# Routed results of a mixture of experts, added into sums in DRAM instead of gathered by token

## Chip, cores and metric

The kernel runs on one core of a Trainium2 chip. The metric is the time of one execution on the device in microseconds (us); lower is better. Five engines work in parallel, each in the order of its own program, and meet at semaphores: TensorE (PE, matmuls), VectorE (DVE), ScalarE (ACT), GpSimd (POOL), and SyncE (SP), which issues DMAs. GpSimd issues the indirect ones.

## What is computed

Two residual blocks over 2048 rows of 256 numbers: slot attention with a GRU (three rounds), then a mixture of experts, which the change is about. Of the reference, this part matters:

```python
def _swiglu(flat, gate_w, up_w, down_w):
    g = flat @ gate_w.T
    up = flat @ up_w.T
    return jax.nn.silu(g) * up @ down_w.T
...
out = _swiglu(flat, shared_gate, shared_up, shared_down)
logits = flat @ router_w.T
probs = jax.nn.softmax(logits, axis=-1)
top_vals, top_idx = jax.lax.top_k(probs, TOP_K)
top_vals = top_vals / (top_vals.sum(-1, keepdims=True) + 1e-09)
combine = jnp.sum(jax.nn.one_hot(top_idx, E_ROUTED, dtype=flat.dtype) * top_vals[..., None], axis=1)
routed = jnp.zeros_like(flat)
for e in range(E_ROUTED):
    eo = _swiglu(flat, routed_gate[e], routed_up[e], routed_down[e])
    routed = routed + combine[:, e:e + 1] * eo
return (out + routed).reshape(orig_shape)
...
x = x + jnp.tanh(g_ffn[0]) * _L0_ffn_ref(_layernorm(x, axis=-1), ...)
```

H is 256, DFF 1024, there are 7 routed experts and each token takes two of them.

## The kernel before

The attention comes first and takes some 730 us. Then the experts run as 30 **units**. A unit is one expert over one group of token rows: seven shared units of 256 rows in front ("A"), 22 routed units, and one last shared unit ("L"). A routed unit is large (256 rows, "B") or small (128 rows, "S"); their order is `BBS` six times and then four `B`. A unit runs as 8 **steps** (a small one 4), each a slice of the hidden width: on TensorE the gate product, the up product, and the down product of three steps earlier (`LAG`); on ScalarE silu (L1826) and the high half of the hidden values (`hid_hi`, L1804); on VectorE their product with up (`hid`, L1888) and the low half (`hid_lo`, L1854). Every fp32 product is made of three matmuls on high and low halves (L105 to L107). Steps are numbered from 0 over all units: step 28 is in the fourth shared unit, step 48 begins the seventh, step 56 begins the first routed unit.

**Weights.** A unit's weights come in six pieces of 512 KB. SyncE loads a piece into one of three raw buffers (L1343), ScalarE makes its high half (`a_hi`, `b_hi`, L1347), VectorE its low half (`a_lo`, `b_lo`, L1350), which frees the raw buffer. `piece_at` says in which step of which unit a piece is split. The raw buffers lie over the `x` columns of shared units, so loading starts when six of them are through (L1657, 48 up products).

**Routing.** During shared units 2 to 4 VectorE works out, in numbered steps, the softmax of the logits, the best two experts, how many units each expert gets, and the place of each token's two rows in a list ordered by expert (`place_of`, step 31). TensorE counts tokens in step 27. GpSimd then scatters the normalised rows (`xn`) by 32 indirect DMAs of 128 rows into a DRAM tensor, `expert_in` (L2140). SyncE loads a unit's rows from there (`ex_rows`, L1647), the first after all 32 scatters; TensorE transposes them (L1681), ScalarE and VectorE make their high and low halves (`h_hi`, L1817; `h_lo`, L1877).

**Results.** ScalarE takes a routed unit's rows out of PSUM in step 3 of the next unit (`y_rows`, L1811), SyncE stores them to DRAM (`expert_out`, L1651), among the loads of weights. When the last but one unit is stored, GpSimd gathers by 16 indirect DMAs the earlier of each token's two rows (`y_low`, L2133); after the last store, 16 gathers bring the later (`y_high`). VectorE multiplies each by its share and adds it to the residual (L1859, L1864), and SyncE stores each tile of 128 rows (L1670).

SyncE, ScalarE and VectorE run through hand-written lists, so an instruction that waits holds up all that follows it on its engine.

## Time and profile before

| | us |
|---|---|
| median of 3 executions (1271.04 to 1276.38) | 1271.29 |
| the profiled execution | 1271.27 |
| its span in the profile | 1269.5 |
| PE busy | 1201.2 |
| DVE busy | 886.9 |
| ACT busy | 683.0 |
| POOL busy | 216.1 |
| granted TensorE clock, mean | 0.984 of full |

A group row names line, engine, operation, output and inputs, the number of instructions, busy time and mean duration, and the idle time of the engine just before them with what ended it. In rows of order in time the numbers in front are start and duration. A matmul of 256 columns shows 0.28 us though the next one starts 0.12 us after it: matmuls are pipelined. Rows with a `q` after the engine are DMA issues, not busy time.

### The profile page before, as it was taken

What the parts mean: (1) busy time and instruction counts of PE and PEld (TensorE: products, weight loads), DVE (VectorE), ACT (ScalarE), POOL (GpSimd) and SP (SyncE); (2) the same over time, 40 slices, a digit from 0 to 9 for tenths busy, and PEclk for the clock granted to TensorE, in tenths of its full rate; (3) what the DMA queues carried; (4) which work ended last, traced back from release to release, by engine and by line L of the source; (5) the groups of instructions that cost most, each with busy time, mean ns of one, the idle gap of its engine ahead of it and who ended that gap; (6) DMA issues with size and microseconds to landing.
All of it is one profiled execution on the core that took longest, in us unless ns stands there. A gap on an engine that the chain in (4) does not pass through costs nothing.

```text
span 1269.5 us, 19971 instructions
## 1 busy us (share of the span) xinstructions
PE 1201.2 (95%) x7279; PEld 1051.8 (83%) x7279; DVE 886.9 (70%) x1650; ACT 683.0 (54%) x1090; POOL 216.1 (17%) x236
## 2 busy tenths in 40 slices
PE   5999999999999999999999999998999999999991
PEld 3788778887878888787778799998999998999991
DVE  6587754667776566777567774647787787787874
ACT  5676643338664333766543243236676676676750
POOL 3531025300001440000036200270000000000045
PEclk8999999999999999999899999999999999999996
DMA  4200050000000000000220000046677777777745
GB/s 136 91 1 1 1 170 22 1 1 1 1 1 35 1 1 1 1 1 1 100 76 26 1 10 1 26 150 217 198 229 228 230 228 225 223 231 228 242 149 149
DMA packets 57759, 115.18 MB, mean 91 GB/s; under 512 B 6077, under 2 KB 34622, under 8 KB 57662
## 3 DMA queue, kind: packets, MB, share of 16 engines
q1 hardware_dynamic: 53454, 105.50, 26.5%
q0 software_dynamic: 3072, 8.39, 2.1%
q8 instruction: 58, 0.95, 0.3%
q14 instruction: 39, 0.32, 0.1%
q10 hardware_dynamic: 1136, 0.02, 0.0%
HBM read 97.34 MB, written 16.55 MB: 90 GB/s over the span
## 4 chain that ended last, share of the span: by engine, by line
PE 77%; DVE 7%; ACT 5%; POOL 4%; issue 3%; DMA 2%; DVEq 1%; POOLq 0%; SPq 0%; ACTq 0%
PE quad L105 24%; PE quad L106 24%; PE quad L107 24%; POOL expert_in L2140 2%; DMA w_raw<-in_w 1%; DVE ring_lo L1112 1%; POOL y_high L2133 1%; PE quad L848 1%; ACT E L974 1%; PE quad L864 1%; ACT E L980 1%; DVE racc L1122 1%; ACT ring_hi L969 1%; PE quad L1681 1%; DVE b_lo L1350 1%
## 5 line engine op out<-in xcount | busy, mean ns | idle before, releaser
L1826 ACT ACTIVATE act_g<-quad 128x256 f32<-128x256 f32 x216 | 82.4, 382 | 141.4 <-PE quad L107 140.7
L105 PE MATMUL quad<-h_hi,a_hi 128*128 128x256 f32 x480 | 138.3, 288 | 9.5 <-DVE hid L1888 3.1
L106 PE MATMUL quad<-h_hi,a_lo 128*128 128x256 f32 x480 | 135.6, 282 | 0.0
L107 PE MATMUL quad<-h_lo,a_hi 128*128 128x256 f32 x480 | 135.4, 282 | 0.0
L1888 DVE TENSOR_TENSOR hid<-act_g,quad 128x256 f32<-128x256 f32 x216 | 90.4, 418 | 61.7 <-PE quad L107 58.8
L105 PE MATMUL quad<-ring_hi,v_hi 128*128 128x512 f32 (+1 forms) x312 | 126.7, 406 | 4.1 <-DVE ring_lo L1112 3.1
L1112 DVE TENSOR_TENSOR ring_lo<-E,ring_hi 128x512 fp32r<-128x512 f32 (+1 forms) x156 | 108.3, 733 | 26.7 <-ACT ring_hi L969 26.3
L105 PE MATMUL quad<-h_hi,k_hi 128*128 128x512 f32 (+1 forms) x312 | 124.9, 400 | 0.7 <-DVE mx L1092 0.7
L974 ACT ACTIVATE E<-E,neg_max,key_rstd 128x2048 f32<-128x2048 f32 (+1 forms) x39 | 81.9, 2099 | 78.6 <-DVE neg_max L1101 78.6
L106 PE MATMUL quad<-ring_hi,v_lo 128*128 128x512 f32 (+1 forms) x312 | 123.5, 396 | 0.0
L106 PE MATMUL quad<-h_hi,k_lo 128*128 128x512 f32 (+1 forms) x312 | 123.3, 395 | 0.0
L107 PE MATMUL quad<-ring_lo,v_hi 128*128 128x512 f32 (+1 forms) x312 | 123.2, 395 | 0.0
L107 PE MATMUL quad<-h_lo,k_hi 128*128 128x512 f32 (+1 forms) x312 | 122.3, 392 | 0.0
L1092 DVE CUSTOM_DVE_ANT_0 E<-quad,rstd_all 128x1024 f32<-128x1024 f32 (+1 forms) x78 | 94.5, 1223 | 27.4 <-PE quad L107 15.7
L969 ACT ACTIVATE ring_hi<-E 128x512 fp32r<-128x512 f32 (+1 forms) x156 | 92.3, 624 | 32.4 <-PE quad L107 31.1
L1350 DVE TENSOR_TENSOR b_lo<-w_raw,b_hi 128x1024 fp32r<-128x1024 f32 x72 | 88.1, 1224 | 29.9 <-ACT b_hi L1347 29.6
L1309 POOL TENSOR_TENSOR u_lo<-u_f,u_hi 128x512 fp32r<-128x512 f32 x24 | 39.0, 1647 | 397.2 <-ACT u_hi L985 397.2
L105 PEld LDWEIGHTS quad<-h_hi,a_hi 128*128 128x128 f32 x480 | 91.6, 191 | 12.2 <-issue 6.2
L1350 DVE TENSOR_TENSOR a_lo<-w_raw,a_hi 128x1024 fp32r<-128x1024 f32 x66 | 80.7, 1223 | 18.8 <-ACT a_hi L1347 18.3
L1347 ACT ACTIVATE b_hi<-w_raw 128x1024 fp32r<-128x1024 f32 x72 | 76.1, 1057 | 30.3 <-DMA w_raw<-in_w 30.3
L106 PEld LDWEIGHTS quad<-h_hi,a_lo 128*128 128x128 f32 x480 | 91.7, 191 | 0.0
L107 PEld LDWEIGHTS quad<-h_lo,a_hi 128*128 128x128 f32 x480 | 91.6, 191 | 0.0
(277 smaller groups left out, 3272.0 us busy)
## 6 DMA issues: line engine op xcount, KB each, us to landing
w_raw<-in_w SPq DMA_DIRECT2D x138, 512.0 KB, 4.5
expert_in<-zeros SPq DMA_DIRECT2D x2, 2432.0 KB, 16.0
ex_rows<-expert_in SPq DMA_DIRECT2D x17, 256.0 KB, 4.6
expert_out<-y_rows SPq DMA_DIRECT2D x16, 256.0 KB, 3.9
racc<-rinv SPq DMA_DIRECT2D x12, 256.0 KB, 3.8
a_raw<-in_w SPq DMA_DIRECT2D x6, 512.0 KB, 5.1
x_rows<-in_x SPq DMA_DIRECT2D x4, 512.0 KB, 7.7
ctx_rows<-in_ctx SPq DMA_DIRECT2D x3, 512.0 KB, 9.5
```

The lines of the kernel that those rows point to most:

```text
L105: nc.tensor.matmul(dst, w_hi, m_hi, start=start, stop=False)
L106: nc.tensor.matmul(dst, w_lo, m_hi, start=False, stop=False)
L107: return nc.tensor.matmul(dst, w_hi, m_lo, start=False, stop=stop)
L969: nc.scalar.activation(ring_hi[0:r, n % RING, :], piece(t, c, r), ACT.Copy).then_inc(hi_done, 1)
L974: nc.scalar.activation(tile_of(t, r), tile_of(t, r), ACT.Exp, bias=neg_max[0:r, p:p + 1], scale=g.key_rstd[0:r, t:t + 1], accum_out=zsum[0 ...
L1092: nc.vector.tensor_tensor_reduce(out=E[0:r, :, slot, :], in0=quad[0:r, 2 * h:2 * h + 2, :], in1=rstd_all[0:r, 2 * h * CW:(2 * h + 2) * CW] ...
L1112: nc.vector.tensor_tensor(ring_lo[0:r, n % RING, :], piece(t, c, r), ring_hi[0:r, n % RING, :].bitcast(F32), ALU.subtract).then_inc(lo_don ...
L1309: ins = nc.gpsimd.tensor_tensor(u_lo[c][:, e, :], u_f[c % 2][:, e, :], u_hi[c][:, e, :].bitcast(F32), ALU.subtract)
L1347: nc.scalar.activation(g.w_hi[w][m][:, cols], raw, ACT.Copy).then_inc(g.w_hi_done, 1)
L1350: nc.vector.tensor_tensor(g.w_lo[w][m][:, cols], raw, g.w_hi[w][m][:, cols].bitcast(F32), ALU.subtract).then_inc(g.w_split[k], 1)
L1826: nc.scalar.activation(act_g[:, k % HIDDEN], gates[:, k % 2, :], ACT.Silu).then_inc(act_done, 1)
L1888: nc.vector.tensor_tensor(hid[:, k % HIDDEN], act_g[:, k % HIDDEN], gates[:, 2 + k % 2, :], ALU.mult).then_inc(hid_done, 1)
```

## The change

- **Results.** Rows in `expert_in` have 258 numbers: the row, then the token's number (counted from 1) and its share. When a unit's rows have arrived, VectorE reads these two (`places_of`) and makes a target row and a share. ScalarE multiplies by the share while it takes the results out of PSUM, and GpSimd adds each tile of 128 rows by one indirect DMA into a DRAM tensor of sums, one row per token (an empty place has token number 0 and goes to a row behind the 2048). The adds of a unit wait for those of the unit before, and so does `y_rows`. At the end SyncE loads the sums in four DMAs, and VectorE adds them in four instructions. SyncE stores the result in five DMAs, not 16.
- **Scatters.** Since the share is part of the row, the 16 scatters of each token's earlier place go first; VectorE then, in step 42, writes the other shares into `xn`, and the other 16 follow.
- **Routing** runs from step 15 to 29, not 16 to 35, and in fewer instructions in several parts.
- **Weights.** There are four raw buffers. They lie over the columns of the first four shared units, so loading starts after 32 up products. A routed unit's columns lie over those of the fifth and sixth.
- **Rows.** A unit's rows are loaded ahead of its first weight piece, not behind its second; behind a small unit they are transposed and split one step earlier. The last shared unit uses the columns that the layer norm has left, and needs no transposes.

```diff
-RAW = 3
+RAW = 4
...
-        g.in_dram = nc.dram_tensor("expert_in", (PLACES, D), F32).ap()
-        g.out_dram = nc.dram_tensor("expert_out", (PLACES, D), F32).ap()
+        g.in_dram = nc.dram_tensor("expert_in", (FILLED, ROW), F32).ap()
+        g.sums = nc.dram_tensor("routed", (S + P, D), F32).ap()
...
+                for h in range(DH):
+                    sp.dma_start(g.sums[0:S, h * P:(h + 1) * P].rearrange("(t p) d -> p t d", p=P),
+                                 g.zeros[:, 0:P].unsqueeze(1).broadcast_to([P, NT, P])).then_inc(g.cleared, 16)
...
+def columns_at(u):
+
+    if KINDS[u] in "BS":
+        return X_AT + u % 2 * UW
+    return (u if u < HEAD else S // UW - UNITS + u) * UW
...
         def load_rows(u):
             if u >= HEAD + 2:
-                sp.wait_ge(x_cols_pe, u - 1)
+                sp.wait_ge(meta_done, u - 1 - HEAD)
             if u == HEAD:
                 sp.wait_ge(scattered, 16 * 2 * NT)
...
         sp.wait_ge(units_known, 1)
-        sp.wait_ge(up_pe, (HEAD - 1) * FT)
-        for u in range(HEAD - 1, UNITS - 1):
+        sp.wait_ge(up_pe, X_AT // UW * FT)
+        for u in range(HEAD - 1, END):
             e = sp.value_load(g.expert_of[0:1, u + 1 - HEAD:u + 2 - HEAD], min_val=0, max_val=ROUTED)
             for i in range(PIECES):
+                if i == (4 if u + 1 == HEAD else 0) and u + 1 < END:
+                    load_rows(u + 1)
                 weight_piece(nc, a, sp, "load", g, u + 1, i, e)
-                if i == 4 and u > HEAD:
-                    store_rows(u - 1)
-                if i == (3 if u + 1 == HEAD else 1):
-                    load_rows(u + 1)
-        store_rows(UNITS - 2)
...
+        sp.wait_ge(added, 16 * tiles_up_to(END))
+        for c in range(NC):
+            sp.dma_start(routed[:, c * TPC:(c + 1) * TPC, :], g.sums[c * CW:(c + 1) * CW, :].rearrange(
+                "(t p) d -> p t d", p=P)).then_inc(routed_here[c], 16)
...
-            if f == (2 if small(k) else 5) and HEAD <= u + 1 < UNITS:
+            if f == (1 if small(k) else 5) and HEAD <= u + 1 < END:
                 x_transposes(u + 1)
...
             act.wait_ge(down_pe, FIRST[u + 1])
-            act.wait_ge(stored, u * 16)
-            nc.scalar.activation(flat(y_rows[:, 0:n]), outs[:, u % 2, 0:n * D], ACT.Copy).then_inc(y_rows_done, 1)
+            act.wait_ge(meta_done, u - HEAD + 1)
+            if u > HEAD:
+                act.wait_ge(added, 16 * tiles_up_to(u))
+            for i in range(tiles_of(u)):
+                ins = nc.scalar.activation(y_rows[:, i, :], outs[:, u % 2, i * D:(i + 1) * D], ACT.Copy,
+                                           scale=share_of[:, u % 4, i:i + 1])
+            ins.then_inc(y_rows_done, 1)
...
+        def places_of(u):
+
+            n, at = tiles_of(u), u % 4
+            no = x_rows[:, u % 2, 0:n, D]
+            nc.vector.scalar_tensor_tensor(of_place[:, at, 0:n], no, 0.0, nobody[:].broadcast_to([P, n]),
+                                           ALU.is_equal, ALU.mult)
+            nc.vector.tensor_copy(share_of[:, at, 0:n], x_rows[:, u % 2, 0:n, D + 1])
+            dve.drain()
+            nc.vector.scalar_tensor_tensor(target[:, at, 0:n], of_place[:, at, 0:n], -1.0, no, ALU.add, ALU.add
+                                           ).then_inc(meta_done, 1)
...
+            if k == 42:
+                dve.wait_ge(scattered, 16 * NT)
+                nc.vector.tensor_copy(g.xn[:, :, D + 1], g.share[:, 1, :]).then_inc(high_shares, 1)
...
+        def add_rows(u):
+
+            pool.wait_ge(y_rows_done, u + 1)
+            if u > HEAD:
+                pool.wait_ge(added, 16 * tiles_up_to(u))
+            for i in range(tiles_of(u)):
+                nc.gpsimd.indirect_dma_start(
+                    g.sums[:, :], bass.IndirectOffsetOnAxis(ap=target[:, u % 4, i:i + 1], axis=0), y_rows[:, i, :], None,
+                    compute_op=ALU.add).then_inc(added, 16)
...
-        for i in range(2 * NT):
+        pool.wait_ge(low_shares, 1)
+        for i in range(NT):
             scatter(i)
-        for t in range(NT):
-            gather(y_low, 0, t, got_low)
-        for t in range(NT):
-            gather(y_high, 1, t, got_high)
+        pool.wait_ge(high_shares, 1)
+        for i in range(NT, 2 * NT):
+            scatter(i)
+        for u in range(HEAD, END):
+            add_rows(u)
```

The end of GpSimd's program, before:

```order
L2140 DMA expert_in<-xn,place_of 5120x256 x32
L2133 DMA y_low<-expert_out,place_of 128x256 x16
L2133 DMA y_high<-expert_out,place_of 128x256 x16
```

and now (`routed` are the sums, `target` the rows to add to):

```order
L2182 DMA expert_in<-xn,place_of 4864x258 x32
L2175 DMA routed<-y_rows,target 2176x256 x38
```

The 32 gathers at the end are gone, and 38 adds stand in their place, spread over the units.

ScalarE in the last two steps of the first small unit, before (`act_g` is silu, `h_hi` the high half of the next unit's rows, `hid_hi<-quad` that of hidden values turned on TensorE):

```order
L1826 ACTIVATE act_g<-quad 128x256
L1347 ACTIVATE a_hi_112<-w_raw_160 128x1024
L1804 ACTIVATE hid_hi<-quad 128x256
L1826 ACTIVATE act_g<-quad 128x256
L1811 ACTIVATE y_rows<-quad 128x512
L1817 ACTIVATE h_hi<-quad 128x2x256
L1347 ACTIVATE a_hi_112<-w_raw_158 128x1024
L1804 ACTIVATE hid_hi<-quad 128x256
```

and now:

```order
L1852 ACTIVATE act_g<-quad 128x256
L1843 ACTIVATE h_hi<-quad 128x2x256
L1365 ACTIVATE a_hi_112<-w_raw_158 128x1024
L1826 ACTIVATE hid_hi<-quad 128x256
L1852 ACTIVATE act_g<-quad 128x256
L1835 ACTIVATE y_rows<-quad,share_of 128x256 x2
L1365 ACTIVATE a_hi_112<-w_raw_159 128x1024
L1826 ACTIVATE hid_hi<-quad 128x256
```

`h_hi` has moved ahead of the third weight piece of the small unit, `y_rows` is two instructions, and the pieces come from four raw buffers in turn.

SyncE at the weights of the first routed unit, before:

```order
L1343 DMA w_raw_158<-in_w 128x1024
L1647 DMA ex_rows<-expert_in 128x2x256
L1343 ISA
L1343 DMA w_raw_159<-in_w 128x1024
L1343 ISA
L1343 DMA w_raw_160<-in_w 128x1024
```

and now:

```order
L1361 DMA w_raw_161<-in_w 128x1024
L1671 DMA ex_rows<-expert_in 128x2x258
L1361 ISA
L1361 DMA w_raw_158<-in_w 128x1024
L1361 ISA
L1361 DMA w_raw_159<-in_w 128x1024
```

In both the rows stand behind the fourth piece and ahead of the fifth; the fourth goes to a buffer of its own now.

## Rows read from the trace of the kernel before

**Rows 1.** The page: busy time of TensorE; weight split on VectorE and ScalarE.
```profile
PE 1201.2 (95%) x7279; PEld 1051.8 (83%) x7279; DVE 886.9 (70%) x1650; ACT 683.0 (54%) x1090; POOL 216.1 (17%) x236
...
L1350 DVE TENSOR_TENSOR b_lo<-w_raw,b_hi 128x1024 fp32r<-128x1024 f32 x72 | 88.1, 1224 | 29.9 <-ACT b_hi L1347 29.6
...
L1347 ACT ACTIVATE b_hi<-w_raw 128x1024 fp32r<-128x1024 f32 x72 | 76.1, 1057 | 30.3 <-DMA w_raw<-in_w 30.3
```
**Rows 2.** Windows at the end: stretch, busy per engine, clock, DMA share, GB/s.
```profile
1244.00:1252.00 8.00, 0.00 (x0) 0.00 (x0) 2.58 (x7) 0.00 (x0) 6.03 (x6) 0.67 0.46 128
```
**Rows 3.** Waits of TensorE from 800 us on: total, times, longest.
```profile
PE quad L105 <- DVE h_lo L1877: 7.0, 8, 1.3
...
PE quad L1738 <- DVE hid_lo L1854: 3.0, 6, 0.7
PE quad L105 <- DVE a_lo L1350: 2.5, 3, 1.0
PE quad L105 <- DVE b_lo L1350: 2.4, 3, 1.0
```
**Rows 4.** Silu of steps 28, 42, 43 and 56 in order of time.
```profile
801.55 0.39 ACT L1826 ACTIVATE act_g<-quad 128x256 f32<-128x256 f32 x1 [5.46 <-PE quad L107]
...
834.74 0.39 ACT L1826 ACTIVATE act_g<-quad 128x256 f32<-128x256 f32 x1 [1.46 <-PE quad L107]
...
836.89 0.39 ACT L1826 ACTIVATE act_g<-quad 128x256 f32<-128x256 f32 x1 [1.46 <-PE quad L107]
...
871.92 0.39 ACT L1826 ACTIVATE act_g<-quad 128x256 f32<-128x256 f32 x1 [1.54 <-PE quad L107]
```
**Rows 5.** The end in order of time: last unit's rows, last gather, last shared addition.
```profile
1232.29 0.59 ACT L1811 ACTIVATE y_rows<-quad 128x512 f32<-128x512 f32 x1
...
1261.15 0.95 POOL L2133 DMA_INDIRECT y_high<-expert_out,place_of  x1 [0.30 <-issue]
...
1265.51 0.75 DVE L1871 SCALAR_TENSOR_TENSOR x1b<-quad,tg_f,x1b 128x512 f32<-128x512 f32 x1
```
**Rows 6.** Chain of waits: the first scatter, and the last one with its landing.
```profile
816.52 1.24 POOL expert_in L2140
...
857.03 3.24 DMA expert_in<-xn,place_of
```
**Rows 7.** DMA issues: count, size, median us from issue to landing.
```profile
w_raw<-in_w SPq DMA_DIRECT2D x138, 512.0 KB, 4.5
...
ex_rows<-expert_in SPq DMA_DIRECT2D x17, 256.0 KB, 4.6
expert_out<-y_rows SPq DMA_DIRECT2D x16, 256.0 KB, 3.9
...
expert_in<-xn,place_of POOLq DMA_INDIRECT x32, 2.5
```
**Rows 8.** Windows: a stretch full of loads, and one at the end.
```profile
8.00:12.00 4.00, 3.91 (x16) 2.77 (x16) 3.19 (x15) 1.03 (x4) 2.54 (x2) 1.00 1.07 343
...
1260.00:1264.00 4.00, 0.00 (x0) 0.00 (x0) 1.22 (x4) 0.00 (x0) 1.80 (x2) 0.50 0.71 203
```
**Rows 9.** Routing on VectorE in order of time.
```profile
803.49 1.85 DVE L2022 SCALAR_TENSOR_TENSOR units<-quad,units 128x7 f32<-128x7 f32 x8
...
809.66 1.35 DVE L2060 TENSOR_TENSOR after<-after 128x2 f32<-128x2 f32 x6
...
815.38 0.26 DVE L2096 TENSOR_TENSOR place_of<-spot 128x16 uint32<-128x16 f32 x2
```
**Rows 10.** Around the third small unit's end, in order of time.
```profile
1008.18 0.39 ACT L1826 ACTIVATE act_g<-quad 128x256 f32<-128x256 f32 x1 [1.04 <-PE quad L107]
...
1009.41 1.07 ACT L1347 ACTIVATE a_hi<-w_raw 128x1024 fp32r<-128x1024 f32 x1
...
1012.49 0.35 PE L105 MATMUL quad<-h_hi,a_hi 128*128 128x256 f32 x1 [0.94 <-DVE a_lo L1350]
...
1019.73 0.38 ACT L1811 ACTIVATE y_rows<-quad 128x256 f32<-128x256 f32 x1
```

More of the change, by code:

```diff
@@ L1622, in small, with tiles_up_to @@
         return KINDS[STEP[k][0]] == "S"
-    def weights_of(u):
-        return 0 if u < HEAD else u % 2
     def tiles_of(u):
         return 1 if KINDS[u] == "S" else TPU
+    def tiles_up_to(u):
+        return sum(tiles_of(v) for v in range(HEAD, u))
     def rows(dram, u):
@@ new lines, in sync @@
+        for c in range(NC):
+            sp.dma_start(routed[:, c * TPC:(c + 1) * TPC, :], g.sums[c * CW:(c + 1) * CW, :].rearrange(
+                "(t p) d -> p t d", p=P)).then_inc(routed_here[c], 16)
+        for first, last in ((0, TPC), (TPC, 2 * TPC), (2 * TPC, 3 * TPC), (3 * TPC, NT - TPU), (NT - TPU, NT)):
+            if last < NT:
+                sp.wait_ge(res_done, -(-last // TPC))
+            else:
+                sp.wait_ge(y_added, HEAD + TAIL)
+            sp.dma_start(out[first * P:last * P, :].rearrange("(t p) d -> p t d", p=P), hand.x1_tiles(first, last)
+                         ).then_inc(result_stored, 16)
@@ L1838, in step @@
                 hand.high_columns(act, (k - 8) // 2)
-            if f == (3 if small(k) else 6) and HEAD <= u + 1 < UNITS:
+            if f == (2 if small(k) else 6) and HEAD <= u + 1 < END:
                 x_high(u + 1)
@@ L1889, in step @@
                                     ).then_inc(hid_done, 1)
-            if f == (3 if small(k) else 6) and HEAD <= u + 1 < UNITS:
+            if f == (2 if small(k) else 6) and HEAD <= u + 1 < END:
                 x_low(u + 1)
+                places_of(u + 1)
             if k and not small(k - 1):
@@ L2055, in units_up_to @@
         def units_up_to():
-            nc.vector.tensor_copy(after[:], units[:])
+            each = units[:, :, 0:ROUTED].unsqueeze(2).broadcast_to([P, 2, ROUTED, ROUTED])
+            nc.vector.tensor_tensor(sums[:], up_to[:].unsqueeze(1).broadcast_to([P, 2, ROUTED, ROUTED]), each, ALU.mult)
             dve.drain()
-            for e in range(1, ROUTED):
-                nc.vector.tensor_tensor(after[:, :, e:e + 1], after[:, :, e - 1:e], after[:, :, e:e + 1], ALU.add)
-                dve.drain()
+            nc.vector.reduce_sum(after[:, :, 0:ROUTED], sums[:], AX.X)
+            dve.drain()
         def first_places():
```

280 lines of the change are left out of this document (139 added, 141 removed).

## The prediction

> **What bounds the kernel now.** I read the page's engine table first: TensorE is busy in 1201.2 of 1269.5 us [rows 1]. A gain must come from the places where TensorE stands still. The windows over the end show the largest: from 1244 on it runs nothing, while GpSimd gathers and results are stored [rows 2]. The waits of TensorE from 800 us on show the second: small pieces on `h_lo`, on split weights and on `hid_lo` [rows 3]. The third lies before the first routed unit, and the silu activations, one per step, show it. An undisturbed step there takes 2.15 us (834.74 to 836.89). Steps 28 to 42 (801.55 to 834.74) took 33.2 us where 30.1 are due, and steps 42 to 56 (to 871.92) took 37.2 where 30.5 are due with one set of transposes [rows 4].
>
> **The end, the largest term.** The rows of the last routed unit leave PSUM at 1232.29 + 0.59 = 1232.9; the span ends at 1269.5, so 36.6 us follow. They hold a store, the `y_high` gathers on GpSimd until 1261.15 + 0.95, their landing, and two additions and a store around the last shared addition at 1265.51 [rows 5]. The change takes all gathers away. In their place, counted from 1232.9:
> - two indirect adds. The scatters started every (857.03 - 816.52)/31 = 1.31 us, and the last landed 3.24 us after its start [rows 6]. No row shows an accumulating transfer. From below it is a scatter, 2.5 us to landing; from above a load of rows and then a store of rows, 4.6 + 3.9 = 8.5 [rows 7]. I take 4.0, near the scatter. The second is issued at +1.5 and landed at +5.5.
> - four loads of 512 KB: the first lands after 4.5 us as the weights do [rows 7], the others 1.6 us apart at the 343 GB/s of a full window [rows 8]: +10.1, 11.7, 13.3, 14.9.
> - VectorE is free when TensorE ends, at +11 at the latest. It adds four chunks at 1.22 us each (the weight split has that shape [rows 1]), the last one from +14.9 to +16.1. Then a drain and the last shared addition, 0.75 [rows 5]: +17.2. The earlier stores go beside this. The last store, 0.4 to issue and some 2 us to land: +19.7.
>
> 36.6 - 19.7 = 16.9 us gained. Bounds: an add at 2.5 us gives +18, an add at 8.5 us with loads at the 203 GB/s that the end shows now [rows 8] gives +28: 8 to 19 us gained.
>
> The Trainium skill, DMA: Bandwidth & Descriptors (Rules for kernel authors), says that an accumulating DMA reads its destination and writes it later, so each must be waited for before the next touches the same bytes. By that the landing is a round trip longer than a scatter's, near the upper bound, and the sum would be 4.5 us smaller.
>
> **Before the first routed unit.** `place_of` is ready at 815.38 + 0.26, and the scatters start at 816.52 [rows 6, 9]. In the new order the token count stands at step 23, not 27, so `units_each` starts 4 x 2.15 = 8.6 us earlier, at 794.9. From there to `place_of` took 12.1 us. Seven of the eight comparisons become three instructions (1.85 us for eight), the six running sums (1.35) two, which saves some 2 us, and a shared addition of 0.75 moves in [rows 5, 9]: places at about 804.5. But the scatters now wait for the shares as well: ten small instructions at 0.23, three copies and the two products of step 28, 3.5 us: 808. This work puts VectorE at most 3 us behind at step 29. TensorE needs the product of two steps back, 4.3 us, so the 3.1 us that steps 28 to 42 lose now should go, and step 42 comes at 831.6, not 834.7.
>
> The 16 low scatters land at 808 + 15 x 1.31 + 3.2 = 831. The high shares are written in VectorE's step 42, at 833.3, so the wait that the change adds there costs nothing, by 2 us. Queued behind it on VectorE would be the step's `hid_lo` and all later products. The 16 high scatters then land at 833.6 + 19.6 + 3.2 = 856.4, the old ones at 860.3 [rows 6]. What follows is as before: SyncE issues the row load and weight pieces 4 and 5 only then, and ScalarE, in order, stands at piece 4 in step 52. From the landing to step 56 it took 871.92 - 860.27 = 11.6 us, so step 56 comes at 868.0. Gain 3.9 us. The early load of pieces 0 to 3 is worth nothing more: the stall behind it, the scatters, is late next. Bounds: 0 (shares at 812, so that step 42 waits) and 7 (high scatters straight behind the low ones).
>
> **The routed stage.** The three kinds of stall sum to 7.0 on `h_lo` in eight waits, 4.9 on weights, 3.0 on `hid_lo` [rows 3], 15 us over six small units. One of these shows the order behind them: ScalarE in the last step of the small unit does silu (1008.18), `y_rows`, `h_hi` and only at 1009.41 weight piece 3, 1.07; after its split on VectorE TensorE resumes at 1012.49, 4.3 us after that silu, having waited 0.94, and before that some 0.88 on `h_lo`, the mean of eight [rows 3, 10]. The change moves transposes and `h_hi` one step forward, so the stall on `h_lo` goes. The other grows instead: piece 3 now stands behind silu (0.28) and two copies (0.3 each: one shows 0.38 with the overlap) and ends at +1.95, then `hid_hi` 0.4, `hid_lo` 0.35 and the split 1.23: +3.95. So 0.35 us are gained, not 1.8. The `hid_lo` stalls come from ScalarE standing before a load (30.3 us of its time on `b_hi` alone, nearly all hidden [rows 1]). The fourth raw buffer lets a load start four steps ahead, 8.6 us against a landing of 4.5, and removes them, 3.0 us, or 0.5 each. Six times 0.85 is 5.1 us less about 0.4 for a load that is still late; with the transposes that the last unit no longer needs, 0.44, again 5.1 us. Bounds: all stalls gone, 15; and -3, from the three small instructions per unit on VectorE (22 x 0.7 us, which the spare 0.3 us per step and the steps without a split hide but for a part).
>
> New waits: before each `y_rows` ScalarE waits for the adds of the unit before. Behind it stand `hid_hi`, weight pieces and silu, and TensorE after two steps. The tightest pair is a large unit and then a small one, `y_rows` in the silu step of 1008.18 and at 1019.73 [rows 10]: 11.3 us, less 0.35 of stall, 0.6 of copy and 1.4 of issue. A landing of up to 8.9 us is hidden; between large units, eight steps apart, up to 15.
>
> **Sum.** 16.9 + 3.9 + 5.1 = 25.9 us. The profiled execution took 1271.27 us with a span of 1269.5, and the median is 1271.29, so 1271.3 - 25.9 = 1245.4: I say 1245. Earlier stages stay: the zeroing of the sums, 2 MB more, runs beside TensorE long before its first use, and 13 tiny memsets on VectorE cost 0.4 us at most.
>
> **Rivals.**
> - Slower adds, read and then write: landing near 8.5, the small units still just covered, the end 4.5 less: 1250. For it: a destination must be read; against it: only 128 KB each.
> - Four buffers and earlier rows remove all stalls of the small units, 15.5 in place of 5.1: 1235. For it: TensorE's wait rows name nothing else; against it: ScalarE's order around 1009.
> - Nothing is won at the scatters: the shares come late, step 42 waits, and step 56 stays: 1249 to 1250.
> - The change works at the end alone: 1254.
> - The other side: the adds land so late that they bind. From 8.9 us on ScalarE holds TensorE six times, from 15 us at each of the 16 large units, and the end grows by the same. A landing of L costs (L - 4) + 6 (L - 8.9); at L = 11.9 that eats the 25.9 us, and at L = 14 it is 10 + 31 = 41, so 1286. Against it: both halves of such a transfer together show 8.5 us [rows 7]; for it: DMA carries weights through the whole stage.
>
> **How the numbers follow.** Forecast (1240 to 1249, its own range) 0.52; slow adds 0.14; all stalls gone 0.12; nothing at the scatters 0.10; the end alone 0.06; binding adds 0.04; 0.02 for near no change. For 8 in 10 I go from 1236 to 1255, which leaves out the binding adds and the ends of the rest. Below 0.5% (6.4 us) a measurement can't tell from no change: faster 0.94, same 0.02, slower 0.04.
>
> **What would show it.** In the changed profile: no gathers on GpSimd; the last add landed some 4 us after its issue; TensorE idle some 9 us at the end; the last high scatter landed 24 us after step 42's product; nearly no wait on `h_lo` at the small units, but one of about 1.6 us on split weights behind each; ScalarE never waiting for an add. I am wrong if adds land beyond 9 us, if the weight waits of TensorE vanish in the routed stage, or if the four loads of the sums take over 12 us.

## The result and the profile after

| | median us | runs | profiled execution | its span | TensorE busy |
|---|---|---|---|---|---|
| before | 1273.84 | 1271.04 to 1276.75, 4 | 1271.27 | 1269.5 | 1201.2 |
| after | 1260.87 | 1257.97 to 1263.32, 4 | 1258.77 | 1257.0 | 1210.9 |

The changed kernel is faster, by a ratio of 0.9904 with an interval of 0.988 to 0.9929. The forecast was 1245, with 1236 to 1255 for 8 in 10: the sign was right and about half of the gain is missing. Between the two profiled executions it is 12.5 us where the sum said 25.9.

The silu of step 8 starts at 744.90 before and 744.89 after, so up to there nothing differs. From there the kernel can be cut at silu rows. Each number below is the difference of two such rows (the last one ends with the span). Step 209 is the second step of the last unit.

| stretch | before | after | difference | predicted |
|---|---|---|---|---|
| step 8 to 28 | 56.6 | 65.3 | +8.7 | 0 |
| 28 to 42 | 33.2 | 30.7 | -2.5 | -3.1 |
| 42 to 56 | 37.2 | 37.6 | +0.4 | -0.8 |
| 56 to 209 | 356.0 | 352.9 | -3.1 | -5.1 |
| 209 to the end | 41.6 | 25.7 | -15.9 | -16.9 |

The largest miss stands in a stretch for which the prediction had no term at all. Windows of the changed kernel over it (stretch, TensorE busy and instructions, granted clock, DMA share, GB/s):

```profile
760.00:765.00 5.00, 5.00 (x46) 1.00 0.00 0
765.00:770.00 5.00, 5.00 (x32) 0.67 0.00 0
770.00:775.00 5.00, 5.00 (x26) 0.50 0.01 3
775.00:780.00 5.00, 5.00 (x24) 0.50 0.00 0
780.00:785.00 5.00, 5.00 (x30) 0.62 0.00 0
```

TensorE is busy all the time, with about half the instructions: its granted clock is 0.50, the 1.2 GHz level. The silu rows of steps 15 to 18 in the timeline of ScalarE show what that costs:

```profile
762.51 0.39 ACT L1852 ACTIVATE act_g<-quad 128x256 f32<-128x256 f32 x1 [0.54 <-PE quad L110]
769.32 0.38 ACT L1852 ACTIVATE act_g<-quad 128x256 f32<-128x256 f32 x1 [6.12 <-PE quad L110]
779.99 0.38 ACT L1852 ACTIVATE act_g<-quad 128x256 f32<-128x256 f32 x1 [9.98 <-PE quad L110]
783.83 0.38 ACT L1852 ACTIVATE act_g<-quad 128x256 f32<-128x256 f32 x1 [3.15 <-PE quad L110]
```

The steps take 6.8, 10.7 and 3.8 us. The four chunks of logits lie here, two at the end of step 15 and two at the end of step 16; before they lay one per step in steps 16 to 19, a step with one took 3.93 us and the clock was 1.00. A chunk is 16 small matmuls, so a step with two has 32. Step 23 of the changed kernel is at 794.60 and before at 786.82, 7.8 us; the rest of the 8.7 is mostly TensorE's wait for `taken` (0.6, below), ahead of the token count.

The waits of TensorE between 795 and 1240 (total, times, longest), to be held against [rows 3]:

```profile
PE quad L108 <- DVE b_lo L1368: 5.4, 3, 1.8
PE quad L108 <- DVE a_lo L1368: 5.4, 3, 1.8
PE quad L1702 <- DMA ex_rows<-expert_in: 4.2, 1, 4.2
PE quad L1800 <- DVE taken L2026: 0.6, 1, 0.6
```

The waits on `h_lo` (7.0) and `hid_lo` (3.0) are gone. Those on split weights have grown from 4.9 to 10.8, one of 1.8 behind each of the six small units. 4.2 us go to the rows of the first routed unit; before it was 1.8:

```profile
PE quad L1681 <- DMA ex_rows<-expert_in: 1.8, 1, 1.8
```

The last two links of the chain of waits ahead of it in the changed kernel are the last scatter's landing and that load:

```profile
864.60 2.53 DMA expert_in<-xn,place_of
867.14 2.72 DMA ex_rows<-expert_in
```

Behind that wait the clock falls again, which it does not in the kernel before. A window of the changed kernel, then of the one before:

```profile
870.00:874.00 4.00, 4.00 (x19) 0.50 0.94 326
```

```profile
870.00:874.00 4.00, 3.11 (x27) 1.00 0.72 241
```

By the silu rows this cost little, since other work fills the same time. From the last scatter's landing to step 56 it is 11.3 us in the changed kernel and 11.6 before. It is 11.2 in e5_raw3, whose clock is at half for 3.4 us there instead of 6.8, and 11.0 in e8_memset, where it stays at 1.00.

The end, from the timelines of GpSimd, SyncE and VectorE, answers to [rows 2, 5]:

```profile
1236.98 1.55 POOL L2175 DMA_INDIRECT routed<-y_rows,target  x1 [13.42 <-ACT y_rows L1835]
1238.84 1.75 POOL L2175 DMA_INDIRECT routed<-y_rows,target  x1 [0.30 <-issue]
...
1242.75 2.03 SPq L1684 DMA_DIRECT2D routed_here<-routed  x4
...
1246.76 1.23 DVE L1886 TENSOR_TENSOR x1a<-x1a,routed_here 128x1024 f32<-128x1024 f32 x1 [0.73 <-DMA routed_here<-routed]
...
1252.61 0.75 DVE L1892 SCALAR_TENSOR_TENSOR x1b<-quad,tg_f,x1b 128x512 f32<-128x512 f32 x1
```

The last unit's rows are ready at 1236.7 (1235.87 + 0.83), and 20.3 us follow, where 36.6 followed before: 16.3 us gained.

In the page the adds stand as the first row, and in the list of DMA issues (median us from issue to landing) as the second:

```profile
L2175 POOL DMA_INDIRECT routed<-y_rows,target x38 | 64.8, 1704 | 310.3 <-ACT y_rows L1835 305.4
...
routed<-y_rows,target POOLq DMA_INDIRECT x38, 6.0
```

### The profile page after: what moved, and what is told of

It reads as the page before. It is cut to its first block, busy times and chain, and to the rows that moved or that the text cites. A ratio compares the mean times of both kernels' runs of the same rounds, so it can differ in the third digit from the quotient of the medians.

```text
span 1257.0 us, 19975 instructions
## 1 busy us (share of the span) xinstructions
PE 1210.9 (96%) x7275; PEld 1064.8 (85%) x7275; DVE 882.4 (70%) x1643; ACT 684.1 (54%) x1105; POOL 250.9 (20%) x244
## 4 chain that ended last, share of the span: by engine, by line
PE 80%; DVE 7%; ACT 5%; issue 3%; DMA 2%; POOL 2%; DVEq 1%; SPq 0%; POOLq 0%; ACTq 0%
PE quad L108 25%; PE quad L109 24%; PE quad L110 24%; POOL expert_in L2182 1%; DVE ring_lo L1115 1%; PE quad L851 1%; ACT E L977 1%; PE quad L867 1%; ACT E L983 1%; DVE racc L1125 1%; ACT ring_hi L972 1%; PE quad L1702 1%; DMA x_rows<-in_x 1%; DMA routed<-y_rows,target 1%; DMA routed_here<-routed 1%
## 5 line engine op out<-in xcount | busy, mean ns | idle before, releaser
L2175 POOL DMA_INDIRECT routed<-y_rows,target x38 | 64.8, 1704 | 310.3 <-ACT y_rows L1835 305.4
L1115 DVE TENSOR_TENSOR ring_lo<-E,ring_hi 128x512 fp32r<-128x512 f32 (+1 forms) x156 | 108.2, 733 | 26.0 <-ACT ring_hi L972 25.7
L1368 DVE TENSOR_TENSOR b_lo<-w_raw,b_hi 128x1024 fp32r<-128x1024 f32 x72 | 88.0, 1223 | 19.6 <-ACT b_hi L1365 19.5
L108 PEld LDWEIGHTS quad<-h_hi,a_hi 128*128 128x128 f32 x480 | 94.3, 196 | 6.8 <-issue 5.9
## 6 DMA issues: line engine op xcount, KB each, us to landing
expert_in<-zeros SPq DMA_DIRECT2D x2, 2451.0 KB, 25.6
```

The lines of the kernel that those rows point to most:

```text
L108: nc.tensor.matmul(dst, w_hi, m_hi, start=start, stop=False)
L1115: nc.vector.tensor_tensor(ring_lo[0:r, n % RING, :], piece(t, c, r), ring_hi[0:r, n % RING, :].bitcast(F32), ALU.subtract).then_inc(lo_don ...
L1368: nc.vector.tensor_tensor(g.w_lo[w][m][:, cols], raw, g.w_hi[w][m][:, cols].bitcast(F32), ALU.subtract).then_inc(g.w_split[k], 1)
L2175: nc.gpsimd.indirect_dma_start(g.sums[:, :], bass.IndirectOffsetOnAxis(ap=target[:, u % 4, i:i + 1], axis=0), y_rows[:, i, :], None, compu ...
```

## The experiments

All twelve kernels were timed in three rounds beside the kernel before, in three groups: the kernel before had medians of 1270.99 (with e1_spread, e2_before_pairs, e3_boundary and e5_raw3), 1271.64 (with e3a_act, e4_rows_last, e6_all and e7_plain_adds) and 1274.75 us (with the other four). So between groups the ratios compare better than the medians. Executions of one kernel differ by up to 9 us (the kernel before: 1267.67 to 1276.41 in one group). Part of that lies ahead of the change: over the profiled executions, step 8 starts anywhere from 743.3 to 748.0. So beside the median stands the profiled execution's distance from the silu of step 8 to its end. It was 524.6 before and 512.1 after.

| kernel | median us | ratio to before, interval | 8 to 28 | 28 to 42 | 42 to 56 | 56 to 209 | 209 to end | 8 to end |
|---|---|---|---|---|---|---|---|---|
| after | 1260.87 | 0.9904 (0.988 to 0.9929) | 65.3 | 30.7 | 37.6 | 352.9 | 25.7 | 512.1 |
| e1_spread | 1257.95 | 0.9887 (0.9846 to 0.9928) | 56.8 | 30.4 | 38.4 | 356.2 | 25.8 | 507.5 |
| e2_before_pairs | 1275.77 | 1.0036 (1.0015 to 1.0057) | 64.5 | 33.2 | 36.5 | 358.6 | 41.6 | 534.4 |
| e9_apart | 1260.98 | 0.9894 (0.987 to 0.9918) | 63.4 | 30.7 | 37.6 | 356.0 | 25.7 | 513.3 |
| e8_memset | 1255.91 | 0.9855 (0.9835 to 0.9876) | 65.3 | 30.7 | 34.6 | 353.4 | 26.1 | 510.0 |
| e4_rows_last | 1262.00 | 0.9915 (0.9892 to 0.9937) | 61.9 | 30.7 | 38.2 | 356.4 | 25.8 | 513.0 |
| e3_boundary | 1248.27 | 0.981 (0.9773 to 0.9847) | 65.3 | 30.7 | 37.7 | 343.1 | 25.9 | 502.7 |
| e3a_act | 1257.73 | 0.9892 (0.9857 to 0.9927) | 63.8 | 30.7 | 37.5 | 353.4 | 26.1 | 511.4 |
| e3b_dve | 1250.52 | 0.9811 (0.9789 to 0.9834) | 65.3 | 30.7 | 37.7 | 346.3 | 25.6 | 505.7 |
| e5_raw3 | 1260.30 | 0.9897 (0.9862 to 0.9931) | 60.6 | 30.7 | 37.4 | 359.1 | 25.8 | 513.5 |
| e7_plain_adds | 1258.84 | 0.9893 (0.9862 to 0.9925) | 65.3 | 30.7 | 38.0 | 352.8 | 23.8 | 510.6 |
| e10_two | 1244.81 | 0.9763 (0.9737 to 0.9788) | 56.9 | 30.3 | 38.9 | 343.4 | 25.7 | 495.2 |
| e6_all | 1242.92 | 0.9763 (0.9741 to 0.9786) | 56.9 | 30.3 | 39.5 | 343.6 | 25.6 | 495.8 |

**The logits.** Theory: two chunks per step lower TensorE's clock. Rival: the chunks cost that much wherever they stand. One kernel takes the pairs out of the changed kernel, one puts them into the kernel before, one keeps the pairs but sets a step's `up` and `down` matmuls between their halves.

e1_spread, on the changed kernel (and the token count and routing two steps later):

```
-            if k in (15, 16):
-                hand.logits(pe, 2 * k - 30)
-                hand.logits(pe, 2 * k - 29)
+            if 15 <= k < 15 + NC:
+                hand.logits(pe, k - 15)
```

> The changed kernel with the logits of one chunk in each of steps 15 to 18 (as in the kernel before, one step earlier) and the whole routing chain two steps later; nothing else. Theory (clock): in the changed kernel the granted TensorE clock is 0.50 from 767 to 783 us, where two chunks of logits of 16 and 8 columns run back to back twice, and that costs 7.8 us by step 23. Spread, the clock stays at 1.00, steps 15 to 18 take 3.9 us each, and step 28 comes at about 801.6 instead of 810.2. The shares come two steps later, which gives back 1 to 2 us at the scatters: span 1257.0 to about 1250, ratio to the kernel before about 0.984. Rival (waits): TensorE is held by data, since the logits wait for the last low columns of step 14; then spreading moves nothing by more than 1 us, and the span stays at 1256 to 1258.

e2_before_pairs, on the kernel before:

```
-            if 16 <= k < 16 + NC:
-                hand.logits(pe, k - 16)
+            if k in (16, 17):
+                hand.logits(pe, 2 * k - 32)
+                hand.logits(pe, 2 * k - 31)
```

> The kernel before with one edit: its four chunks of logits run two each in steps 16 and 17, not one each in steps 16 to 19; nothing else moves. Theory (clock): the granted clock falls to its half within these steps and the kernel before loses what the changed one lost, 6 to 8 us up to step 22; less may reach the end, since the first routed unit waits for the scatters: 1271.3 to about 1278, ratio 1.005. Rival (the fall has to do with the earlier place, beside the layer norm's last transposes, or with data waits): clock 1.00, ratio 1.000.

e9_apart, on the changed kernel:

```
             up_or_gate(k, k % 2, 0).then_inc(gate_pe, 1)
             ...
+            if k in (15, 16):
+                hand.logits(pe, 2 * k - 30)
             up_or_gate(k, 2 + k % 2, 1).then_inc(up_pe, 1)
             ...
             if k in (15, 16):
-                hand.logits(pe, 2 * k - 30)
                 hand.logits(pe, 2 * k - 29)
```

> The changed kernel's two chunks of logits per step, but with a step's matmuls of `up` and `down` between them (one chunk ahead of `up`, one at the end of the step). If what lowers TensorE's clock is the row of 64 small matmuls without a dense one between: clock 1.00 from 760 to 795 as with one chunk per step, steps 16 to 18 some 5 to 8 us shorter in sum than 6.8, 10.7 and 3.8 us, total 1253 to 1256. If it is the number of them within two steps, wherever they stand: the fall as in the changed kernel, total 1258 to 1262.

Windows with the chunks spread (e1_spread):

```profile
765.00:790.00 25.00, 25.00 (x216) 1.00 0.00 1
```

with the pairs in the kernel before (e2_before_pairs):

```profile
765.00:770.00 5.00, 5.00 (x39) 0.82 0.00 0
770.00:785.00 15.00, 15.00 (x73) 0.50 0.00 1
```

and with the pairs pulled apart (e9_apart):

```profile
770.00:775.00 5.00, 5.00 (x33) 0.71 0.01 3
775.00:780.00 5.00, 5.00 (x26) 0.50 0.00 0
780.00:785.00 5.00, 5.00 (x35) 0.77 0.00 0
```

Spread, the clock stays at 1.00 and the stretch from step 8 to 28 is back at 56.8, 8.5 us shorter. The pairs cost the kernel before 7.9 us in the same stretch (64.5 to 56.6), and its steps 17 to 19 take 6.90, 10.66 and 3.84 us, the changed kernel's own figures. So the theory holds for the place; why the clock falls under these matmuls isn't shown. Dense matmuls between the two chunks of a step did not keep the clock up: 6.90, 9.48 and 3.05 us. The 63.4 us of that stretch are no gain either, for the price of the pairs varies by execution. In the eight profiles with the changed kernel's code there, the stretch from step 8 to 28 is 65.3 us where step 8 came at 744.89 or earlier, and 63.8, 61.9 and 60.6 us where it came at 745.56, 747.46 and 747.76; e9_apart, at 746.45, stands in the row. In the two shortest the clock was back at 1.00 for a while between the two steps (e4_rows_last):

```profile
774.00:776.00 2.00, 2.00 (x20) 1.00 0.03 8
```

So against the 56.8 us of the spread kernel the pairs cost 3.8 to 8.5 us. Of the 8.5 us in the changed kernel's own profile 7.8 stand ahead of step 23, and 0.6 are the wait for `taken`, which e1_spread hasn't either.

The whole of e1_spread is only some 3 us faster than the changed kernel by the medians, less than the 8.5 of that stretch, and e2_before_pairs is 4.8 us slower than the kernel before. The routed stage of e1_spread took 3.3 us more in the profiled execution than the changed kernel's. The clock falls there too, behind small units, and that makes the step 5.4 to 5.9 us long instead of 4.4:

```profile
1056.00:1066.00 10.00, 8.19 (x57) 0.83 0.87 238
```

By the length of that step it fell behind four of the six small units in e1_spread, e4_rows_last and e9_apart, behind five in e5_raw3, and behind two in the changed kernel, e3a_act, e7_plain_adds and e8_memset. The stages' code is the same in most of these. In the profiles where it fell four or five times, step 8 came at 746.45 or later; where it fell twice, at 745.56 or earlier. The kernel before with its logits in pairs has it too (e2_before_pairs: 5.0 to 5.2 us in four places where 3.0 to 3.6 stood), 2.6 us of its loss. Why the two go together wasn't found. A fall costs 1.5 us each time: where the silu row shows less, the step behind is longer by the rest (5.39 and 2.69 us, or 5.95 and 2.04, where 4.4 and 2.1 stand without). So the profile of one execution can be off by 1.5 us per such step.

**The step behind a small unit.** In the changed kernel ScalarE does `y_rows` (0.83) ahead of weight piece 3, and VectorE stands at a `hid_lo` ahead of the weight's split:

```profile
922.59 0.42 DVE L1880 TENSOR_TENSOR hid_lo<-quad,hid_hi 128x256 fp32r<-128x256 f32 x1 [0.70 <-ACT hid_hi L1826]
922.93 1.21 DVE L1368 TENSOR_TENSOR a_lo<-w_raw,a_hi 128x1024 fp32r<-128x1024 f32 x1
...
924.29 0.36 PE L108 MATMUL quad<-h_hi,a_hi 128*128 128x256 f32 x1 [1.81 <-DVE a_lo L1368]
```

The `hid_lo` waits for ScalarE's `hid_hi`, which stands behind the weight piece; the split queued behind it could have run then. e3_boundary changes both orders. ScalarE's half (e3a_act is this alone):

```
-            if f == LAG and HEAD < u <= END:
+            if f == LAG and HEAD < u <= END and not small(k):
                 take_y_rows(u - 1)
             ...
             if piece_at(u, f):
                 weight_piece(nc, a, act, "high", g, *piece_at(u, f))
+            if f == LAG and HEAD < u <= END and small(k):
+                take_y_rows(u - 1)
```

VectorE's half (e3b_dve is this alone):

```
-            if k >= 2 and small(k - 2):
+            late = f == 0 and k >= 2 and small(k - 2)
+            if k >= 2 and small(k - 2) and not late:
                 low(k - 2)
             if k and piece_at(*STEP[k - 1]):
                 weight_piece(nc, a, dve, "low", g, *piece_at(*STEP[k - 1]))
+            if late:
+                low(k - 2)
```

> The changed kernel with two swaps at the end of each small unit: in its last step ScalarE makes the high half of the fourth weight piece ahead of the copies of y_rows, and in the step after VectorE makes that piece's low half ahead of the low half of the hidden values. Theory (order): the wait of TensorE on a_lo and b_lo, 10.8 us in six, is this order alone; with the piece done 0.6 us and 0.75 us earlier the wait falls to under 0.4 each, and the two half-clock spells behind the longest (windows 965 to 975 and 1160 to 1170, clock 0.83 and 0.87), some 3 us, go too: span 1257.0 to about 1245, ratio 0.980. Rival (loads): the pieces come late from DRAM; then the waits stay near 1.8 us each and the span at 1256.

> The ScalarE half of the boundary edit alone: its fourth weight piece ahead of the rows of results in a small unit's last step; VectorE as in the changed kernel. If ScalarE is what TensorE waits for there: the step behind a small unit 3.3 us as with both, total 1248 to 1250. If VectorE's order is (the low half of hidden ahead of the low half of the piece): 4.4 us as in the changed kernel, total 1256 to 1261. Between the two if both engines hold it in a row.

> The VectorE half of the boundary edit alone: in the first step behind a small unit the low half of the weight piece goes ahead of the low half of hidden of two steps before; ScalarE as in the changed kernel. ScalarE's half alone left the step at 4.4 us (1257.7). If VectorE's order alone held it: 3.3 us, total 1247 to 1250 as with both. If each hides the other's: 4.4 us again and 1256 to 1261, only both together help. In between, 3.6 to 4 us: 1251 to 1255.

The same place in e3_boundary:

```profile
921.06 1.22 DVE L1368 TENSOR_TENSOR a_lo<-w_raw,a_hi 128x1024 fp32r<-128x1024 f32 x1
922.20 0.42 DVE L1882 TENSOR_TENSOR hid_lo<-quad,hid_hi 128x256 fp32r<-128x256 f32 x1
```

Counted from the silu of the step (922.57 in the changed kernel, 921.83 here), the split starts 1.13 us earlier. The step takes 3.23 to 3.30 us at all six places instead of 4.32 to 5.85, and the stage 343.1 us instead of 352.9. With VectorE's half alone it is 3.8 us and 346.3; with ScalarE's alone 4.33 to 4.41, with two of the clock's falls as in the changed kernel, and 353.4. VectorE's order is what held TensorE, and once it is mended ScalarE's brings another 0.5 us per small unit. Of the 9.8 us of the stage some 6.7 are the shorter steps (six times 1.1), and 2.9 are the two falls, which went as well. The clock fell behind no small unit in e3_boundary, e3b_dve, e6_all and e10_two, whose stalls there are 0.7 or 1.2 us, nor in the kernel before; but in e2_before_pairs, whose longest stalls there are 1.0 us, it fell behind four: a wait of 0.8 us on `h_lo` and one of 1.0 on split weights 2 us later stand ahead of it, and the same two stand in the kernel before, where it didn't fall. So a short stall is no safeguard by itself.

**The scatters.** Three of the 16 high scatters take twice as long as the others. GpSimd in the changed kernel:

```profile
854.21 0.96 POOL L2182 DMA_INDIRECT expert_in<-xn,place_of  x1 [0.30 <-issue]
855.47 1.99 POOL L2182 DMA_INDIRECT expert_in<-xn,place_of  x1 [0.30 <-issue]
857.76 1.85 POOL L2182 DMA_INDIRECT expert_in<-xn,place_of  x1 [0.30 <-issue]
859.91 1.84 POOL L2182 DMA_INDIRECT expert_in<-xn,place_of  x1 [0.30 <-issue]
862.06 0.96 POOL L2182 DMA_INDIRECT expert_in<-xn,place_of  x1 [0.30 <-issue]
```

and VectorE:

```profile
855.40 1.23 DVE L1368 TENSOR_TENSOR b_lo<-w_raw,b_hi 128x1024 fp32r<-128x1024 f32 x1 [0.19 <-ACT b_hi L1365]
...
857.55 1.23 DVE L1368 TENSOR_TENSOR b_lo<-w_raw,b_hi 128x1024 fp32r<-128x1024 f32 x1 [0.18 <-ACT b_hi L1365]
...
859.70 1.23 DVE L1368 TENSOR_TENSOR b_lo<-w_raw,b_hi 128x1024 fp32r<-128x1024 f32 x1 [0.18 <-ACT b_hi L1365]
...
862.23 1.22 DVE L1368 TENSOR_TENSOR b_lo<-w_raw,b_hi 128x1024 fp32r<-128x1024 f32 x1
```

Each long one begins inside a subtraction, and ends 0.83 us after it (855.40 + 1.23 + 0.83 = 857.46 = 855.47 + 1.99, and likewise the other two). The one at 862.06 began before its subtraction and took 0.96. e8_memset puts something else in VectorE's place, for the first routed unit alone:

```
+        if u == HEAD:
+            nc.vector.memset(g.w_lo[w][m][:, cols].bitcast(F32), 0.0).then_inc(g.w_split[k], 1)
+            return
         nc.vector.tensor_tensor(g.w_lo[w][m][:, cols], raw, g.w_hi[w][m][:, cols].bitcast(F32), ALU.subtract
```

> VectorE fills the low halves of the first routed unit's weights with zeros (a memset with no operand read) in place of the subtractions of 1.23 us; its output is a little less exact for that. If VectorE's subtractions hold up POOL's issues: the three scatters that took 1.84 to 1.99 us take 0.96, the last is issued 2.8 us earlier beside step 50 (7 us or less behind it), step 56 is 2 to 3 us earlier, total 1256 to 1259. If the long issues have another cause (the weights' transfers in those microseconds): three of 1.8 us and more remain, total 1259 to 1262.

VectorE and then GpSimd in it:

```profile
857.13 0.91 DVE L1369 MEMSET b_lo<- 128x1024 f32 x1 [0.43 <-ACT b_hi L1365]
859.28 0.91 DVE L1369 MEMSET b_lo<- 128x1024 f32 x1 [0.43 <-ACT b_hi L1365]
```

```profile
857.32 0.96 POOL L2185 DMA_INDIRECT expert_in<-xn,place_of  x1 [0.30 <-issue]
858.58 1.09 POOL L2185 DMA_INDIRECT expert_in<-xn,place_of  x1 [0.30 <-issue]
859.98 0.96 POOL L2185 DMA_INDIRECT expert_in<-xn,place_of  x1 [0.30 <-issue]
```

The issues at 857.32 and 859.98 begin inside a fill and take 0.96. The one at 858.58 takes 1.09: it begins inside a `hid_lo` of 858.43, a subtraction of the same kind of 0.42 us, and it too ends 0.83 us after that. From step 42 to the last issue it is 21.1 us instead of 23.8, and to step 56 it is 34.6 instead of 37.6. So it is the subtraction that holds GpSimd, at a price of 2.7 us, all of it on the path. The memset is 0.3 us shorter than the subtraction too, and the clock did not fall behind the wait for the rows (1.4 us here, 4.2 in the changed kernel), so the 0.3 us beyond 2.7 may be either. By the Trainium skill, SBUF — State Buffer (Who interferes with whom), a VectorE instruction with two inputs in SBUF contends with a GpSimd instruction that reads SBUF, and one with at most one such input, outside the faster modes, does not; the trace agrees for the two kinds seen here, 1.84 to 1.99 us against 0.96.

e4_rows_last changes SyncE's queue there, since ScalarE had waited 8.99 us for weight piece 4, loaded only behind the rows:

```
             for i in range(PIECES):
-                if i == (4 if u + 1 == HEAD else 0) and u + 1 < END:
+                if i == 0 and HEAD < u + 1 < END:
                     load_rows(u + 1)
                 weight_piece(nc, a, sp, "load", g, u + 1, i, e)
+            if u + 1 == HEAD:
+                load_rows(u + 1)
```

> Only the order of SP's queue ahead of the first routed unit: its last two weight pieces ahead of its rows. ScalarE's wait of 8.99 us on w_raw goes, step 53's silu moves up by about 8 us; TensorE still waits 4 to 5 us for the rows. If ScalarE's wait also held step 56: step 56 1 to 2 us earlier, total 1257 to 1260. If the landing of the last scatter alone sets it: step 56 as before, 1260 to 1261.

ScalarE's wait went as intended, and step 56 came no earlier: 38.2 us from step 42 instead of 37.6. VectorE now has two more subtractions around the last scatters, and a fourth scatter takes 1.49 us, so that its landing came 0.6 us later. From that landing to step 56 it is 11.3 us in both. The path here is the landing of the last scatter, then the rows, then TensorE, which worked without a stop from 870.0 to step 56, for some 5.6 us of it at half clock (windows 868 to 876). That is 2.8 us of matmuls at full clock, an estimate, so what the order would bring without the fall isn't shown.

**The fourth buffer.** e5_raw3 is the changed kernel with `RAW = 3`.

> The changed kernel with three raw weight buffers instead of four. Theory: the fourth buffer removed only the stalls on hid_lo and the late loads, 3.0 us of TensorE waits in the kernel before; with three they come back, ScalarE waits again some 30 us on loads in the routed stage, nearly all hidden, and the span grows by 2 to 4 us, to about 1260. Rival (the buffers carry the routed stage's gain or more): 8 us or more; or nothing at all (under 1 us) if it was the stores among SyncE's loads that made them late.

1260.3 against 1260.87: no difference that can be measured in the whole. TensorE's waits on `hid_lo` stay gone with three buffers, and `h_lo` shows 1.5 us in two. The stage is 359.1, with five falls of the clock where the changed kernel's profile has two; less 1.5 us for each fall, with the step behind it, it is 1.4 us longer than the changed kernel's, about those two waits. The prediction had put 3.0 us on this buffer; what removed the waits on `hid_lo` is another part of the change, which of them wasn't tried.

**The adds.** e7_plain_adds leaves the `compute_op=ALU.add` out, so its rows replace what stands there and the sums are missing.

> The 38 indirect DMAs write their rows and don't add (so the output lacks the sums of the tokens that have two routed experts). It measures the price of adding: landing of one 4 us or less instead of 6.0 (median), issue on POOL near 1.0 instead of 1.55. If the adds' traffic slows the routed stage: that stage 2 us or more shorter than 352.9 and the tail 1 to 2 shorter, total 1256 to 1258. If they are hidden and only the last landing counts: the stage as it is, total 1259 to 1261.

GpSimd at the end, then the page's row for landing:

```profile
1237.09 0.96 POOL L2175 DMA_INDIRECT routed<-y_rows,target  x1 [14.01 <-ACT y_rows L1835]
1238.35 0.96 POOL L2175 DMA_INDIRECT routed<-y_rows,target  x1 [0.31 <-issue]
...
routed<-y_rows,target POOLq DMA_INDIRECT x38, 4.9
```

Adding costs 0.6 us of issue on GpSimd (0.96 against 1.55) and 1.1 us of landing (4.9 against 6.0 in the median). The last one landed 2.4 us after its issue (the loads start at 1240.77) instead of 3.9. The routed stage is the same, 352.8 against 352.9, and the end 1.9 us shorter: that is all that adding costs this kernel.

**Together.** e6_all is e1_spread, e3_boundary and e4_rows_last in one; e10_two leaves e4_rows_last out.

> Three edits on the changed kernel: the logits one chunk per step, ScalarE's and VectorE's weight pieces ahead of the other work in the step behind a small unit, and the first routed unit's last two weight pieces loaded ahead of its rows. If the places found so far are separate and add: 1248.3 (with the two boundary edits) less 3 to 8 us for the logits at full clock, less 1 to 2 for the piece of which ScalarE waited 9 us: 1238 to 1244 us, clock 1.00 from 760 to 855, no fall in the routed stage. If what the logits lose is given back elsewhere (the scatters' landing holds the first routed unit whatever the clock was before): 1246 to 1249.

> One chunk of logits per step and both halves of the boundary edit, without the third edit (SP's order ahead of the first routed unit), which alone gave 1262.0. All three together gave 1242.9. If the third does nothing: 1241 to 1244. If it costs, since VectorE's two more weight splits lengthen two more scatters (four long issues with all three edits, 3 without it in the changed kernel, 2 with the logits spread): 1239 to 1241. If it brings 1 to 2 us: 1244 to 1246.

Windows of e6_all over the logits and behind a small unit:

```profile
760.00:795.00 35.00, 35.00 (x300) 1.00 0.00 1
915.00:925.00 10.00, 9.31 (x79) 1.00 0.92 250
```

The gains add: 495.8 and 495.2 us from step 8 to the end, 16 to 17 less than the changed kernel, 8.4 of it at the logits and 9.3 to 9.5 in the routed stage, less 1.3 to 1.9 given back from step 42 to 56. The shares come two steps later in these kernels, so the low scatters land later, and VectorE waits for them in step 42: 1.6 us in both, 1.7 in e1_spread, none in the changed kernel. The first high scatter then starts 3.6 us after step 42 instead of 1.9. This is e1_spread's:

```profile
838.33 1.20 POOL L2181 DMA_INDIRECT expert_in<-xn,place_of  x1 [2.24 <-DVE xn L1974]
```

TensorE waits for the rows 7.3 us in e6_all, 5.6 in e10_two and 4.2 in the changed kernel. The order of SyncE's queue shows nothing in the time, by 1242.92 against 1244.81 with ranges that overlap. In the profiles it moves two things against each other: the last scatter lands 1.6 us later after step 42 (29.2 against 27.6), and step 56 follows 1.0 us sooner after that (10.3 against 11.3).

In the shorter stage the adds begin to be felt. ScalarE, which waits for none in the changed kernel, waits for one three times in e3_boundary and e6_all and four times in e10_two, by at most 0.8 us. By the medians e10_two and e6_all are 16 and 18 us faster than the changed kernel, and 30 and 29 faster than the kernel before timed beside them.

## Why the prediction was wrong

By its own steps, in order:

- **The end: right.** Predicted 19.7 us from the last unit's rows to the end, measured 20.3. The adds landed at +6.0 (predicted +5.5), the last of them 3.9 us after its issue (4.0). The last shared addition ended at +16.7 (17.2), and the gain was 16.3 us (16.9).
- **Before the first routed unit, up to step 28: the step that failed.** The prediction took the token count at step 23 as "4 x 2.15 = 8.6 us earlier" and let every step ahead of it stand at its old time. It read [rows 4] from step 28 on, where the change had only removed stalls, and never priced the edit that made the earlier count possible, the chunks of logits two per step. That edit held the clock at half for about 17 us (3.3, 5, 5 and 3.8 by the four windows) and cost 7.8 us up to step 23, shown by undoing it and by doing it to the kernel before, 7.8 us there as well. The earlier count added a wait of 0.6 on `taken`, so the stretch lost 8.7 us, two thirds of the 13.4 that are missing. The size is that of this execution: the same pairs cost 3.8 to 8.5 us by execution.
- **From step 28 to the scatters: right, but on a late clock.** 2.5 of the 3.1 us of stalls went. The first scatter came at 817.43, 7.3 us after step 28; predicted were 6.5. The prediction's own terms don't add up to that: 794.9 + 12.1 - 2 + 0.75 is 805.8, not 804.5, and with the 3.5 us behind it 7.7. As the 16 low scatters still landed before step 42, nothing hung on it.
- **The scatters and the first routed unit: mis-sized by 1.2 us.** From step 42 to 56 the sum said 36.4 and it was 37.6. "The 16 high scatters then land at 833.6 + 19.6 + 3.2" counted all of them 1.31 us apart, as [rows 6] had them; three took 1.84 to 1.99 beside weight splits. From the first high issue to the last it was 21.9 us where the sum had 19.6, less 0.7 for a landing of 2.5 us where it had 3.2, and 0.3 less from there to step 56. The trace of before had one such case that the prediction passed over: the issue at 854.05 took 1.41, and ends 0.83 us after the split of 853.39. That "the early load of pieces 0 to 3 is worth nothing more" held. The splits stand among the last scatters because these pieces come early: before, the first of them waited for its piece until 853.39, 18.7 us after step 42, and now it begins 14.6 us after (read from the two traces, not tried). The prediction also had no clock fall behind a longer wait for the rows; it hardly counted here.
- **The routed stage: right in mechanism, 2.0 us short.** The waits on `h_lo` and `hid_lo` went, and one on split weights of 1.8 us stands behind each small unit (predicted 1.6). Missing was that two of them drop the clock, at 1.5 us each: these 2.9 us are more than what is missing. The reason given for `hid_lo`, the fourth buffer, was wrong; three buffers do as well. The sum had the order right (`hid_hi`, `hid_lo`, then the split), but put it on ScalarE, where the weight piece stands behind the copies. Changing that order alone brought nothing; changing VectorE's alone brought 0.6 us per small unit, besides the falls.
- **The adds never bound.** ScalarE waited for none; landing was 3.6 to 8.1 us against the 8.9 that the closest pair allows. The cited rule on accumulating transfers was a rival at 1250; its direction is shown (1.1 to 1.5 us over a plain scatter), and its 4.5 us did not come.

None of the rivals was a loss in a stage that was thought untouched, so the range left it out too.

## What to carry to other kernels

When a change moves small matmuls together, look at the granted clock of that stretch afterwards, and spread them one batch per step beside dense work; here two batches in each of two steps cost 8 us of their stretch in the profiled execution, about half of what the change won at the end, and 3 to 5 us by the medians of whole runs. Price every edit that lets another come earlier, not only the one that is announced. A wait of one engine on another says little until one sees what stands ahead in the waited engine's queue: two swaps of order there brought 10 us, 2.9 of them by the clock, and that is more than the change of buffers, rows and transposes in that stage together (3.1).

## What the runs showed of the hardware

- Matmuls of 16 and 8 columns keep TensorE 100% busy by the profile, and yet its clock fell to 0.50 while two chunks (32 of them) stood in each of two steps; with one chunk per step it stayed at 1.00. The same code lost 3.8 to 8.5 us by execution. Dense matmuls between the chunks didn't prevent it. By the busy rows alone no difference is to be seen.
- Stalls of 1.8 us behind a small unit sometimes drop the clock and sometimes don't, in the same code: 2 to 5 of 6 by kernel and execution, at 1.5 us each. Stalls of 0.7 and 1.2 us never did in the four profiles that have them, but stalls of 0.8 and 1.0 us 2 us apart did in e2_before_pairs, which has four falls, and not in the kernel before.
- The wait for the first routed unit's rows was followed by a fall in every profile where it was 4.2 to 7.3 us, and in none of the three where it was 1.4 to 1.8.
- A scatter issued on GpSimd inside a VectorE subtraction of two SBUF operands ends 0.83 us after the subtraction, 1.84 to 1.99 us in all where it begins within 0.21 us of the subtraction's start, 1.41 to 1.50 where later; beside a memset it takes its normal 0.96.
- An indirect add of 128 rows issues in 1.55 us and a plain one in 0.96; landed in the middle of weight traffic the medians are 6.0 and 4.9, and at the quiet end 3.9 and 2.4.
